# Moving the output norm of two batches from ScalarE and VectorE to GpSimd at the end of a kernel

## The diff under test

GpSimd computes the variance and the shift of span 6 and the outputs of batches 12 and 13; VectorE and ScalarE no longer do. The store of batches 12 and 13 waits for GpSimd's two outputs, and keeps its place in front of the other two.

```diff
@@ sync engine
-            for g, b in ((0, 0), (0, 2), (1, 0)):
-                sp.wait_ge(result_done, g * G + b + 2)
-                sp.dma_start(out[g, :, b:b + 2], residual[g][:, b:b + 2]).then_inc(stored, DMA)
-            sp.wait_ge(result_done, LAYER1 - 1)
+            for b in (0, 2):
+                sp.wait_ge(result_done, b + 2)
+                sp.dma_start(out[0, :, b:b + 2], residual[0][:, b:b + 2]).then_inc(stored, DMA)
+            sp.wait_ge(pool_result_done, 2)
+            sp.dma_start(out[1, :, 0:2], residual[1][:, 0:2]).then_inc(stored, DMA)
+            sp.wait_ge(result_done, G + 1)
             sp.dma_start(out[1, :, 2], residual[1][:, 2]).then_inc(stored, DMA)
             sp.wait_ge(late_result_done, 1)
             sp.dma_start(out[1, :, 3], residual[1][:, 3]).then_inc(stored, DMA)
@@ scalar engine, order of work
             out_squares(13)
             out_squares(14)
             out_root(7)
-            output(12)
-            output(13)
             out_root(8)
             output(14)
@@ vector engine, order of work
             gained(15)
-            out_variance(6)
             out_mean(14)
             ln_scales(8)
             scale_offset(15)
-            out_shifts(6)
             relu_residual(15)
@@ gpsimd
+            def out_variance(s):
+                k0, k1 = SPANS[s]
+                pool.wait_ge(out_squares_done, k1 - LAYER1)
+                nc.gpsimd.tensor_scalar(out_var[:, k0:k1], out_square_sum[:, k0:k1], 1.0 / H, OUT_EPS,
+                                        ALU.mult, ALU.add).then_inc(pool_var_done, 1)
+
             def out_rstd(s):
                 k0, k1 = SPANS[s]
-                pool.wait_ge(out_var_done, s - FIRST_OUT_SPAN + 1)
+                if s == ACT_ROOTS - 1:
+                    pool.wait_ge(pool_var_done, 1)
+                else:
+                    pool.wait_ge(out_var_done, s - FIRST_OUT_SPAN + 1)
                 nc.gpsimd.tensor_tensor(out_scale[:, k0:k1], out_var[:, k0:k1], minus_half[:, 0:k1 - k0], ALU.pow)\
                   .then_inc(out_scale_done, 1)
+
+            def out_shifts(s):
+                k0, k1 = SPANS[s]
+                pool.wait_ge(out_scale_done, s - FIRST_OUT_SPAN + 1)
+                pool.wait_ge(mean_done, k1 - LAYER1)
+                nc.gpsimd.tensor_tensor(out_shift[:, k0:k1], minus_mean[:, k0:k1], out_scale[:, k0:k1], ALU.mult)\
+                  .then_inc(pool_shift_done, 1)
+
+            def output(k):
+                g, b = group(k), place_in_group(k)
+                pool.wait_ge(pool_shift_done, 1)
+                nc.gpsimd.tensor_scalar(residual[g][:, b], residual[g][:, b], out_scale[:, k:k + 1],
+                                        out_shift[:, k:k + 1], ALU.mult, ALU.add).then_inc(pool_result_done, 1)
...
             ln_root(6)
+            out_variance(6)
             out_rstd(6)
+            out_shifts(6)
+            output(12)
+            output(13)
```

More of the change, by code:

```diff
@@ L277, in build @@
         out_scale_done = sem("out_scale_done")
+        pool_var_done = sem("pool_var_done")
+        pool_shift_done = sem("pool_shift_done")
+        pool_result_done = sem("pool_result_done")
         block = ctx.enter_context(nc.Block())
@@ L648, in output @@
                 g, b = group(k), place_in_group(k)
-                act.wait_ge(out_shift_done, span_of(k) - FIRST_OUT_SPAN + 1)
+                act.wait_ge(out_shift_done, span_of(k) - FIRST_OUT_SPAN + (1 if span_of(k) < ACT_ROOTS else 0))
                 nc.scalar.activation(residual[g][:, b], residual[g][:, b], ACT.Identity,
```

## What the kernel has to compute

```python
for l in range(2):
    m_left, m_right, h_lin = h @ W_left[l].T, h @ W_right[l].T, h @ W_lin[l].T + b_lin[l]
    u = (upper triangle with diagonal of h @ m_left.T / temper) + (lower part from h @ m_right.T / temper)
    e = exp(u) * adj
    ctx = (e / (sum(e) + 1e-10)) @ h_lin
    h = relu((ctx - mean) / (std + 0.001) * ln_a[l] + ln_b[l])
s = x + h                                             # 64 batches of 128 x 384
return (s - mean(s)) / sqrt(var(s) + 1e-5)            # the output norm
```

## Baseline

| | before |
|---|---|
| time, median of 3 runs | 121.72 us (121.4 to 122.25) |
| the profiled execution's own time | 123.08 us |
| its span on the slowest core (core 6) | 121.3 us |
| spans of the 8 cores | 118.7 to 121.3 us |
| busy: TensorE, VectorE, ScalarE, GpSimd | 110.2, 87.8, 66.5, 8.6 us |
| last two fortieths of the span (DMA) | 13 and 251 GB/s |

### One profiled run, no edit

How to read it: one execution, slowest core, us unless ns; L and a number is a source line. 1 busy time by engine, 2 the same in 40 slices (tenths; PEclk the granted TensorE clock), 3 DMA queues, 4 the chain that set the end, 5 groups by cost and what they waited for, 6 DMA issues and landing times.

```text
span 121.3 us, 1701 instructions; the slowest of 8 cores (118.7 to 121.3 us)
## 1 busy us (share of the span) xinstructions
PE 110.2 (91%) x595; PEld 99.6 (82%) x595; DVE 87.8 (72%) x231; ACT 66.5 (55%) x138; POOL 8.6 (7%) x22
## 2 busy tenths in 40 slices
PE   6899999999999999999999999999999999998000
PEld 6778888999988889999888899999888899996000
DVE  1458449496957797566998773869679986999980
ACT  4144339420744433797482740597753725889890
POOL 3000000000003002000000302000022020140010
PEclk9999999999999999999999999999999999999965
DMA  3999999998000007000070000000000000300306
GB/s 88 177 285 326 327 342 257 274 186 89 12 0 3 0 5 249 10 0 3 6 253 5 0 0 0 0 0 0 5 0 0 0 3 0 130 0 0 130 13 251
DMA packets 4184, 10.40 MB, mean 86 GB/s; under 512 B 592, under 2 KB 2128, under 8 KB 4176
## 3 DMA queue, kind: packets, MB, share of 16 engines
q1 hardware_dynamic: 4176, 10.29, 30.2%
HBM read 8.72 MB, written 1.57 MB: 85 GB/s over the span
## 4 chain that ended last, share of the span: by engine, by line
PE 85%; DVE 5%; DMA 3%; ACT 2%; issue 1%; SPq 0%; DVEq 0%
PE tile L337 17%; PE tile L335 17%; PE tile L336 17%; PE tile L356 7%; PE c_bank L356 5%; PE u_bank L337 5%; PE u_bank L336 5%; PE u_bank L335 5%; DMA x_in<-x_feat_dram 3%; PE tile L458 2%; PE c_bank L440 2%; PE c_bank L447 2%; PE c_bank L442 2%; ACT L623 1%; DVE z L957 1%
## 5 line engine op out<-in xcount | busy, mean ns | idle before, releaser
L572 ACT ACTIVATE m_hi<-tile 128x512 fp32r<-128x512 f32 x21 | 12.5, 596 | 20.3 <-PE tile L337 17.8
L337 PE MATMUL tile<-ht_hi,w_lo 128*128 128x512 f32 x54 | 21.2, 393 | 0.0
L335 PE MATMUL tile<-ht_hi,w_hi 128*128 128x512 f32 x54 | 21.2, 392 | 0.0
L336 PE MATMUL tile<-ht_lo,w_hi 128*128 128x512 f32 x54 | 21.1, 391 | 0.0
L335 PE MATMUL tile<-w_hi,ht_hi 128*128 128x384 f32 x48 | 16.4, 341 | 0.0
L850 DVE TENSOR_TENSOR m_lo<-tile,m_hi 128x512 fp32r<-128x512 f32 x21 | 14.2, 684 | 2.9 <-ACT m_hi L572 2.6
L337 PE MATMUL tile<-w_hi,ht_lo 128*128 128x384 f32 x48 | 16.2, 337 | 0.0
L336 PE MATMUL tile<-w_lo,ht_hi 128*128 128x384 f32 x48 | 16.2, 337 | 0.0
L335 PE MATMUL u_bank<-m_hi,ht_hi 128*128 128x256 f32 x48 | 13.7, 286 | 0.0
L337 PE MATMUL u_bank<-m_hi,ht_lo 128*128 128x256 f32 x48 | 13.6, 282 | 0.0
L336 PE MATMUL u_bank<-m_lo,ht_hi 128*128 128x256 f32 x48 | 13.6, 282 | 0.0
(11 more groups left out here) (104 smaller groups left out, 216.8 us busy)
## 6 DMA issues: line engine op xcount, KB each, us to landing
residual<-x_tok_dram SPq DMA_DIRECT2D x2, 768.0 KB, 4.4
z<-w_feat_dram SPq DMA_DIRECT2D x6, 192.0 KB, 5.6
residual<-w_feat_dram SPq DMA_DIRECT2D x2, 576.0 KB, 15.1
out_dram<-residual SPq DMA_DIRECT2D x3, 384.0 KB, 2.4
adj<-adj_pair_dram SPq DMA_DIRECT2D x2, 512.0 KB, 10.9
x_in<-x_feat_dram SPq DMA_DIRECT2D x3, 256.0 KB, 5.7
x_in<-x_feat_dram SPq DMA_DIRECT2D x1, 768.0 KB, 11.4
hlin<-w_feat_dram SPq DMA_DIRECT2D x1, 576.0 KB, 8.5
```

What stands on the lines that cost most here:

```text
L335: nc.tensor.matmul(dst, lhs_hi, rhs_hi, start=first, stop=False)
L336: nc.tensor.matmul(dst, lhs_hi, rhs_lo, start=False, stop=False)
L337: return nc.tensor.matmul(dst, lhs_lo, rhs_hi, start=False, stop=last)
L572: nc.scalar.activation(m_hi[:, t % HC, t // HC, :], place(key)[:], ACT.Copy)\
```

## A guess before measuring

The prediction took the VectorE and ScalarE tail, then three backlogged stores on one queue, to bound the kernel; 0.2 us saved at the last store was offset by the first going out 0.15 us later, giving 121.9 us, range 121.2 to 122.9.

## Measured

The kernel needs nearly the same time, 0.47% more.

The changed kernel took 122.53 us (median of 22 runs) against 121.99 us for the kernel before in the runs beside it: the ratio is 1.0047, 95% interval 1.0027 to 1.0067, so it is slower by 0.33 to 0.82 us. The profiled execution took 121.95 us; its spans are 119.3 to 120.1 us. In some executions the cores of a die run slower at a lower granted clock (for instance spans of 132 us at 0.81, where the other cores show 120 us at 0.97); the ratios leave these executions out, and the medians of the one profile that shows it, that of experiment 2, leave out its slow cores 4 and 5.

A forecast was written before the change was run, and what follows sets the result against it.

The forecast's parts named there:

- the sum: At the tail: the backlog moves 0.15 us later and eats the 0.2 us saved at the last store.
- the class: Whole kernel: time within 1% of the kernel before, chance 0.75.
- the sign: Whole kernel: no change to slightly slower.
- two wrong terms: GpSimd's row: 0.4 us for each of two small operations, and 1.2 us for the two outputs.
- The end is set by a backlog of stores, and the first issue counts nearly as much as the last: Last three stores, one in-order queue: 768 KB need about 2.16 us at 364 GB/s, so the first issue matters too.
- GpSimd's row of operations takes 2.9 us and the first store goes out 0.15 us later: GpSimd from about 114.65 us: 0.4 + 0.69 + 0.4 + 1.2 and 0.2 of hand-overs; store near 117.5 us, not 117.37.
- VectorE's saving brings the last store 0.2 us forward: VectorE loses 0.16 and 0.15 us of work, so batch 15's store is issued at about 118.45 us, not 118.67.
- Slower way, 123.5 us, by outputs of 1.2 us and more: GpSimd slow or shut out by VectorE: small operations cost a power each, first store at 119.2 us; slower by over 1%: 0.21.

The follow-up runs named there:

- experiment 2: The kernel before, with only the store of batches 12 and 13 also waiting for ScalarE's root of batch 15; ratio to the kernel before 1.0022 (0.9986 to 1.0058).

## Looking back

### Why the prediction was right, and which step of it failed

The time stayed within 1% and was a little slower, as forecast: 122.53 us against 121.9 predicted. The ratio of 1.0047 says 0.57 us (0.33 to 0.82), where the sum had said about nothing. So the class and the sign were right, and the size and one step were not. Part of what agreed was luck: the length of GpSimd's row came out at 3.0 us for 2.9 because two wrong terms cancelled.

**The main cause of the loss.** The end of this kernel is the drain of 768 KB through full DMA engines, 2.1 us long, and it starts with the store of batches 12 and 13. The change releases that store 0.29 us later (3.12 against 2.83 us after the squares of batch 13), and the end comes 0.35 us later (7.05 against 6.70). Holding back that store alone in the kernel before, by 0.38 us, cost 0.41 us in the trace; splitting it in two in the changed kernel, with all engine work as it was, took the 0.35 us back (end at 6.70 again, ratio to before 1.0000, 0.9962 to 1.0038); one more output of 0.66 us in GpSimd's row moved the end by 0.59 us and the time to 1.0112 (1.0058 to 1.0166) of the kernel before. Only this last ratio is clear of 1; those of the other experiments are too wide to tell them from the kernel before or from the changed one, so the cause rests on the traces, one profiled execution of each kernel with its cores.

**Why the store was later.** GpSimd's outputs are as quick as ScalarE's when nothing is in the way, 0.66 us each against 0.65. But the first one began 0.12 us after VectorE's two-input residual sum of batch 15 and took 0.97 us, 0.31 us more. With that sum turned into a one-input operation of 0.36 us the output took 0.77 us, and the store and the end moved forward by 0.20 and 0.25 us. So 0.20 of the 0.31 us is shown to hang on what VectorE does beside the output; that the other 0.11 us is contention too (the one-input operation or VectorE's statistics still ran beside it) is argued. It is neither GpSimd's speed, as the second output took 0.66 us, nor the small operations: those alone on GpSimd gave an end 0.10 us earlier than before.

The Trainium skill, "SBUF — State Buffer", section "SBUF: two separate sides", says that GpSimd shares a port pair with VectorE, taken as a lock for a whole instruction by whichever starts first, against a VectorE operation in a two-port mode, or one with two SBUF inputs if GpSimd's reads SBUF. For GpSimd's outputs the traces agree: VectorE's shift of one element per partition took 0.46 us instead of 0.13 and ended within 0.01 us of GpSimd's output, and with one input tensor it took 0.18 us. For GpSimd's powers they agree in one order only. In the kernel before, three powers that began after a VectorE operation with two SBUF inputs took 0.91 to 0.97 us instead of 0.69; but such a VectorE operation that began 0.17 us after a power took its usual 0.61 us and was not held for the whole power, and there the measurement decides.

Point by point:

- *The end is set by a backlog of stores, and the first issue counts nearly as much as the last*: right in kind, too weak in degree. The first issue counts in full, and the last hardly or not at all as long as the drain has no holes: with VectorE's shift of batch 14 written with one input tensor the last two stores went out 0.18 us earlier, and the end moved by 0.07 us, less than it varies from core to core. Adding a saving at the last store to a loss at the first one, as if they could cancel, was not sound.
- *GpSimd's row of operations takes 2.9 us and the first store goes out 0.15 us later*: 3.0 us and 0.29 us. The small operations were overestimated (0.19 and 0.24 us, not 0.4 each), the outputs underestimated: 1.62 us instead of 1.2, of which 0.31 us is the longer first output, beside VectorE's residual sum. The prediction had named such contention only for its slow side and left it out of the sum, though the trace of the kernel before had it: three of GpSimd's powers took 0.91 to 0.97 us instead of 0.69. The 0.37 us too much for the small operations and the 0.42 us too little for the outputs nearly cancelled.
- *VectorE's saving brings the last store 0.2 us forward*: this step failed. The last store went out 0.11 us later (4.24 against 4.13). VectorE's moments did come about 0.07 us earlier, but its shift of batch 14 was then held 0.33 us behind GpSimd's output, ScalarE's output of batch 14 started when that was over, and the store queue takes batch 14 before batch 15. Even without that wait the saving is 0.07 us (last store at 4.06 instead of 4.13 with the one-input shift), not 0.2: taking away the variance (0.16 us busy) brought VectorE's next operation forward by 0.06 us only, and taking away the shift (0.15 us busy) brought nothing forward, as the residual sum of batch 15 starts 0.65 us after the operation in front of it with the shift between them and without it.
- *Slower way, 123.5 us, by outputs of 1.2 us and more*: did not happen; the longest output took 0.97 us, and the small operations 0.19 and 0.24 us.

What stays open: the tail accounts for 0.35 us of the 0.57 us. The interval (0.33 to 0.82 us) holds 0.35 us, so there may be no rest. With one more output the tail likewise shows 0.94 us against 1.39 us by the ratio (interval 0.72 to 2.06). The one profile of each kernel can't settle it: the tail starts at 112.4 us before and at 112.6 us after by the medians of the cores, but from core to core it varies by 2.5 and 0.8 us.

### What to carry to other kernels

When the last stores queue behind each other with the DMA engines full, find the issue that starts the drain; work that releases it is the critical path, and engines that finish during the drain could be relieved here with no gain clear of the scatter. Before moving an elementwise operation to GpSimd, look at what VectorE does at the same moment: here a two-input operation of one element per partition was held by GpSimd's output of 384 elements (0.46 us instead of 0.13), and that output by a two-input operation of VectorE (0.97 us instead of 0.66). A trace of the kernel as it stands can show the price: compare the durations of one GpSimd operation with and without such a neighbour. A product with a per-partition value written with one input tensor avoided that wait here (0.18 us against 0.46).

### What the runs showed of the hardware

- GpSimd: tensor_scalar of 128x384 f32 with two per-partition values 0.66 us alone, 0.97 us against a two-input VectorE operation that had begun 0.12 us earlier; 128x2 tensor_scalar 0.19 us, 128x2 power 0.69 us, 128x2 multiply 0.24 us (in all runs it began beside a two-input VectorE operation, so its length alone is not shown). The length of the power says little of other small operations.
- A GpSimd operation lost 0.13 to 0.15 us less than it overlapped VectorE's: the output with an overlap of 0.44 us took 0.31 us more, with 0.24 us 0.11 us more; in the kernel before, a power with an overlap of 0.37 us took 0.22 us more. Beside VectorE's subtraction with one input in PSUM and one in SBUF a power took its 0.69 us.
- A VectorE operation with two SBUF inputs that began 0.17 us after a GpSimd power took 0.61 us, as without it; a 128x1 one that began during a GpSimd output took 0.46 us instead of 0.13.
- VectorE's one-input f32 operations: the output of batch 15 took 0.67 us instead of 0.48 us beside a GpSimd output; beside a max of 0.36 us (and the statistics behind it) GpSimd's output took 0.77 us instead of 0.66. The 128x1 one took 0.18 us and did not wait.
- The DMA engines need about 0.8 us from the issue of a store to its first data, then hold 350 to 393 GB/s over the drain of the changed kernel; the span ends about 1.0 us after the last data.
